# Second index tile loaded and masked ahead of the first norm's statistics, three of its lookup groups ahead of the norm's turns

## What was changed

No instruction is added or removed; their order within each engine changes, and with it that of two loads. The second index tile is loaded ahead of x. VectorE makes its powers and its mask ahead of the first norm's statistics, and the memsets of `step` come ahead of the blank tile. TensorE runs three of the tile's four lookup groups ahead of the norm's turns, where it ran one, and none between turns and gates. Further swaps follow through the whole program on all engines but the loads; of those only the ones nearest to the text are shown.

```diff
@@ sync
             load_first(1)
+            load_idx(1)
             load_x(0)
-            load_idx(1)
             load_idx(2)
@@ scalar
             gate_tanh(1, 1, 0)
+            decay(0, 0)
+            lookup_high(1)
             gate_tanh(0, 0, 0)
-            decay(0, 0)
+            decay_square(1, 0)
             gate_tanh(0, 1, 0)
-            lookup_high(1)
-            decay_square(1, 0)
             multiplier(0)
@@ vector
             groups()
+            byte_steps()
             clear_blank()
             table_parts()
             gate_bias()
             table_spread(0)
             first_powers(0, 0)
             first_powers(0, 1)
-            byte_steps()
             first_masks(0)
...
             first_masks(1)
+            powers(1, 0)
+            powers(1, 1)
+            masks(1)
             ln_stats(1, 0)
             ln_stats(1, 1)
+            ln_mean(1, 0)
+            ln_mean(1, 1)
             softplus(3)
-            ln_mean(1, 0)
+            ln_var(1, 0)
             softplus(4)
-            ln_mean(1, 1)
             softplus(5)
-            ln_var(1, 0)
-            powers(1, 0)
-            powers(1, 1)
+            powers(2, 0)
             softplus(6)
-            masks(1)
             softplus(7)
             ln_shift(1, 0)
             softplus(8)
@@
+            lookup_low(1)
+            powers(4, 1)
+            clamp_square(0)
             gated_x(0)
-            powers(4, 1)
-            lookup_low(1)
-            clamp_square(0)
+            powers(5, 0)
             ln_var(1, 1)
             masks(4)
             normalized_x(0)
             lookup_low(2)
+            powers(5, 1)
+            recurrence(0, 0)
+            ln_shift(1, 1)
             ln_norm_even(1, 1)
-            ln_shift(1, 1)
-            powers(5, 0)
-            recurrence(0, 0)
             recurrence(1, 0)
-            powers(5, 1)
+            masks(5)
             lookup_low(3)
             add_to_x(1, 0)
-            masks(5)
@@
             ln_stats(3, 2)
+            ln_stats(3, 3)
             p_norm(0, 0)
             p_norm(0, 1)
-            ln_stats(3, 3)
@@ tensor
             lookup(1, 0)
+            lookup(1, 1)
+            lookup(1, 2)
             ln_turn(1, 0)
             ln_turn(1, 1)
-            lookup(1, 1)
             gate(1, 0)
             gate(0, 0)
-            lookup(1, 2)
             lookup(1, 3)
@@
             ln_turn(1, 2)
             ln_turn(1, 3)
+            lookup(4, 2)
             turn_back(0)
-            lookup(4, 2)
             gate(0, 1)
@@
             lookup(7, 0)
-            ternary_sum(1, 0)
             lookup(7, 1)
@@
             f_up(3, 0)
+            ternary_sum(1, 0)
             f_up(4, 0)
@@
             weighted(0)
+            ternary_sum(3, 1)
             ln_turn(3, 2)
             ln_turn(3, 3)
-            ternary_sum(3, 1)
             attended(0)
```

More of the change, by code:

```diff
@@ L423, in _ @@
             t_sum_up(6, 0)
+            t_pow(0)
             t_sum_up(1, 1)
             t_sum_up(2, 1)
-            t_pow(0)
             t_sum_up(3, 1)
@@ L578, in _ @@
             gate_tanh(1, 0, 1)
+            gate_tanh(1, 1, 1)
             decay_square(0, 1)
@@ L581, in _ @@
             ln_norm_odd(2, 0)
+            lookup_high(5)
             ternary_mean(0, 1)
-            lookup_high(5)
+            decay(0, 1)
             ln_copy(2, 0)
-            gate_tanh(1, 1, 1)
+            decay_square(1, 1)
             ternary_abs(1)
-            decay_square(1, 1)
-            decay(0, 1)
             lookup_high(6)
@@ L592, in _ @@
             multiplier(1)
-            clear_gap()
+            f_high(0, 0)
             ternary_sign(0)
-            f_high(0, 0)
             lookup_high(7)
             f_silu(1, 0)
+            clear_gap()
             lookup_high(8)
+            f_silu(2, 0)
+            f_high(1, 0)
             ternary_sign(1)
-            f_silu(2, 0)
             ternary_mean(1, 0)
             f_silu(3, 0)
-            f_high(1, 0)
+            f_high(2, 0)
             f_silu(4, 0)
-            f_high(2, 0)
+            f_high(3, 0)
             ln_norm_odd(2, 1)
-            f_high(3, 0)
             f_high(4, 0)
@@ L619, in _ @@
             ternary_mean(2, 0)
+            ternary_sign(2)
             f_high(1, 1)
-            ternary_sign(2)
             ln_norm_odd(3, 0)
             f_silu(3, 1)
+            f_high(2, 1)
             ln_copy(3, 0)
             f_silu(4, 1)
-            f_high(2, 1)
+            ternary_mean(2, 1)
             f_high(3, 1)
-            ternary_mean(2, 1)
+            ternary_out(1)
             f_high(4, 1)
-            ternary_out(1)
             qk_even(0)
             f_silu(5, 1)
+            f_high(5, 1)
             ternary_abs(3)
-            f_high(5, 1)
             s_exp(0, 0)
@@ L637, in _ @@
             ternary_out(2)
+            v_copy(0)
             ternary_mean(3, 0)
-            v_copy(0)
             ln_norm_odd(3, 1)
@@ L644, in _ @@
             ternary_sign(3)
+            ternary_sign(4)
+            qk_even(1)
             ternary_abs(4)
-            qk_even(1)
-            ternary_sign(4)
             ternary_out(3)
             v_copy(1)
+            ln_norm_odd(4, 0)
             ternary_mean(4, 0)
-            ln_norm_odd(4, 0)
             ln_copy(4, 0)
@@ L657, in _ @@
             ternary_sign(5)
+            t_silu(1, 0)
             t_square(0, 0)
-            t_silu(1, 0)
             t_high(0, 0)
@@ L662, in _ @@
             ternary_abs(5)
-            t_square(1, 0)
             t_silu(2, 0)
             t_high(1, 0)
+            t_square(1, 0)
             ternary_out(4)
@@ L674, in _ @@
             t_high(3, 0)
+            t_high(4, 0)
             t_silu(5, 0)
-            t_high(4, 0)
             ln_norm_odd(4, 1)
@@ L681, in _ @@
             ln_copy(4, 1)
-            t_high(5, 0)
-            t_high(6, 0)
             t_square(6, 0)
             t_silu(7, 0)
+            t_high(5, 0)
+            t_silu(0, 1)
             t_square(7, 0)
-            t_silu(0, 1)
             t_high(0, 1)
+            t_high(6, 0)
+            t_silu(1, 1)
             t_square(0, 1)
-            t_silu(1, 1)
             ternary_out(5)
+            t_square(1, 1)
             t_silu(2, 1)
-            t_square(1, 1)
             t_silu(3, 1)
             t_high(1, 1)
+            t_square(2, 1)
             t_high(2, 1)
             t_high(3, 1)
-            t_square(2, 1)
+            t_square(3, 1)
             t_silu(4, 1)
-            t_square(3, 1)
+            t_high(4, 1)
+            t_square(4, 1)
             t_silu(5, 1)
-            t_high(4, 1)
             t_high(7, 0)
-            t_square(4, 1)
             t_silu(6, 1)
+            t_high(5, 1)
             t_square(5, 1)
@@ L708, in _ @@
             t_silu(7, 1)
-            t_high(5, 1)
             t_square(7, 1)
@@ L984, in _ @@
             ln_stats(1, 3)
-            powers(2, 0)
             powers(2, 1)
+            powers(3, 0)
             ln_mean(1, 2)
             ln_mean(1, 3)
-            powers(3, 0)
             masks(2)
@@ L1001, in _ @@
             lookup_low(2)
+            powers(5, 1)
+            recurrence(0, 0)
+            ln_shift(1, 1)
             ln_norm_even(1, 1)
-            ln_shift(1, 1)
-            powers(5, 0)
-            recurrence(0, 0)
             recurrence(1, 0)
-            powers(5, 1)
+            masks(5)
             lookup_low(3)
             add_to_x(1, 0)
-            masks(5)
+            powers(6, 0)
             ln_stats(2, 0)
@@ L1016, in _ @@
             ln_var(2, 0)
-            powers(6, 0)
             lookup_low(4)
@@ L1022, in _ @@
             masks(6)
+            ternary_clamp(0)
             lookup_low(5)
-            ternary_clamp(0)
+            ln_low(2, 0)
             powers(7, 0)
-            ln_low(2, 0)
+            clamp_square(1)
             powers(7, 1)
+            masks(7)
+            lookup_low(6)
+            powers(8, 0)
             ternary_cut(0)
-            masks(7)
-            powers(8, 0)
-            clamp_square(1)
             f_mult(0, 0)
-            lookup_low(6)
             powers(8, 1)
@@ L1038, in _ @@
             f_low(0, 0)
+            lookup_low(7)
             recurrence(1, 1)
             ternary_signed(0)
-            lookup_low(7)
             f_mult(1, 0)
             lookup_low(8)
+            add_to_x(1, 1)
             ternary_hat(0)
-            add_to_x(1, 1)
             ln_stats(2, 2)
+            f_mult(2, 0)
             ln_mean(2, 2)
-            f_mult(2, 0)
             ln_stats(2, 3)
+            ternary_sub(0)
             ln_mean(2, 3)
-            ternary_sub(0)
             ln_var(2, 1)
@@ L1057, in _ @@
             f_low(2, 0)
+            f_low(3, 0)
             f_mult(4, 0)
             ternary_add(0)
-            f_low(3, 0)
             ln_low(2, 1)
@@ L1064, in _ @@
             f_low(4, 0)
-            ternary_cut(1)
-            ternary_signed(1)
```

(64 more changed lines are left out.)

## The computation

```python
def reference(...):
    x = L0_attn_x
    x = x + _L0_attn_ref(_layernorm(x, axis=-1), ...)  # gates: block-diagonal 16x16; h = a * h + gated x over time
    x = x + _L0_ffn_ref(_layernorm(x, axis=-1), lut, gate_idx, up_idx, down_idx)
    x = x + _L1_attn_ref(_layernorm(x, axis=-1), Wq, Wk, Wv, Wo)  # attention over features, 256 x 256 scores
    x = x + _L1_ffn_ref(_layernorm(x, axis=-1), w_gate_up, w_proj)
    return x

def _L0_attn_ref(x, a_param, ig_w, ig_b, ag_w, ag_b):
    gate_x = sigmoid(block_diagonal_linear(x, ig_w, ig_b))
    gate_a = sigmoid(block_diagonal_linear(x, ag_w, ag_b))
    log_a = -8.0 * gate_a * softplus(a_param)
    multiplier = sqrt(1.0 - exp(2.0 * log_a))  # 1 at the first step
    normalized_x = x * gate_x * multiplier
    # scan over time: h = exp(log_a) * h + normalized_x

def _L0_ffn_ref(x, lut, gate_idx, up_idx, down_idx):
    # every weight is lut[idx], a table of 16 values
    h = silu(x @ lut[gate_idx].T) * (x @ lut[up_idx].T)
    return h @ lut[down_idx].T

def _L1_ffn_ref(x, w_gate_up, w_proj):
    # ternary_quant: per group of 64 weights, sign times the mean of the magnitudes where over half of it
    gate, up = split(x @ ternary_quant(w_gate_up).T)
    return rms_norm(silu(gate) * up) @ ternary_quant(w_proj).T
```

## The kernel as it stood

| What | Value |
|---|---|
| time, median of 3 runs | 124.13 us (124.04 to 124.53) |
| the profiled execution's own time | 124.21 us |
| its span (slowest core, core 7) | 122.7 us |
| granted TensorE clock, mean | 1.00 on core 7, 0.997 at least on the others |
| TensorE matmul busy | 115.2 us (94%) |
| VectorE busy | 99.8 us (81%) |
| ScalarE busy | 87.3 us (71%) |
| GpSimd busy | 29.5 us (24%) |
| first warm-up product starts | 2.15 us |
| first lookup starts | 8.26 us |
| first norm's statistics start | 8.36 us |
| powers of the second tile | 9.57 us, 0.76 us long |
| power of the variance (GpSimd) | 9.74 us, 0.81 us long |
| second sequence's turns of the first norm | 24.34 us |

### Profiler output for the unedited kernel

One profiled execution on the slowest core, in us unless ns is written; L12 is line 12 of the kernel. 1 busy time (PEld: TensorE's weight loads), 2 busy tenths in 40 slices (PEclk: granted clock), 3 DMA queues, 4 the chain that ended last, 5 costly groups with the idle time before them and its releaser, 6 DMA issues.

```text
span 122.7 us, 2859 instructions; the slowest of 8 cores (121.5 to 122.7 us)
## 1 busy us (share of the span) xinstructions
PE 115.2 (94%) x1051; PEld 88.1 (72%) x1051; DVE 99.8 (81%) x251; ACT 87.3 (71%) x172; POOL 29.5 (24%) x55
## 2 busy tenths in 40 slices
PE   2998899999999999999999999999969999999990
PEld 1346455664475679998995788666669999999990
DVE  2599999999697999999867698199587999976661
ACT  4102699939899995786379568687799999678720
POOL 6508603303000000320220002201300456327720
PEclk9999999999999999999999999999999999999999
DMA  3986099994000000023006001500430000000022
GB/s 38 160 214 232 18 70 206 288 160 56 0 0 5 3 0 5 0 32 53 0 3 74 17 0 17 71 0 0 45 46 0 0 0 0 3 5 0 0 86 88
DMA packets 5950, 6.12 MB, mean 50 GB/s; under 512 B 560, under 2 KB 5168, under 8 KB 5936
## 3 DMA queue, kind: packets, MB, share of 16 engines
q1 hardware_dynamic: 3792, 4.36, 13.6%
q0 software_dynamic: 2144, 1.57, 12.1%
HBM read 6.98 MB, written 0.52 MB: 61 GB/s over the span
## 4 chain that ended last, share of the span: by engine, by line
PE 82%; DVE 10%; DMA 3%; issue 1%; POOL 1%; ACT 0%; SPq 0%; DVEq 0%
PE bank L1202 57%; PE bank L1251 17%; PE bank L1219 3%; DMA idx<-first_idx 3%; PE bank L1303 2%; PE bank L1382 1%; DVE mask L847 1%; DVE xr L946 1%; DVE xn L812 1%; DVE power L833 1%; PE bank L1270 1%; DVE power L823 1%; POOL ln_rs L389 1%; DVE mask L840 1%; DVE n_lo L816 1%
## 5 line engine op out<-in xcount | busy, mean ns | idle before, releaser
L1251 PE MATMUL bank<-mask,table 128*32 128x512 fp8e4 (+1 forms) x384 | 22.4, 376 | 0.5 <-DVE mask L847 0.5
L389 POOL TENSOR_TENSOR ln_rs<-ln_ve,minus_half 128x2 f32<-128x2 f32 x8 | 7.0, 880 | 53.6 <-DVE ln_ve L802 53.5
L1251 PEld LDWEIGHTS bank<-mask,table 128*32 128x32 bf16 x384 | 10.6, 95 | 10.1 <-issue 1.9
L1202 PE MATMUL bank<-n_hi,tw 128*128 128x256 f32 x64 | 16.7, 296 | 1.2 <-DVE n_lo L816 1.2
L1202 PE MATMUL bank<-n_lo,tw 128*128 128x256 f32 x64 | 15.8, 282 | 0.0
L394 POOL TENSOR_TENSOR t_acc<-t_acc,t_sq 128x256 f32<-128x256 f32 x12 | 10.2, 848 | 18.2 <-ACT t_sq L552 17.8
L1202 PEld LDWEIGHTS bank<-n_hi,tw 128*128 128x128 f32 x64 | 12.2, 191 | 1.8 <-DVE n_lo L816 1.8
L1202 PE MATMUL bank<-n_hi,fw_hi 128*128 128x256 f32 x44 | 13.2, 301 | 0.0
L1202 PE MATMUL bank<-n_hi,fw_lo 128*128 128x256 f32 x44 | 12.4, 282 | 0.0
L1202 PE MATMUL bank<-n_lo,fw_hi 128*128 128x256 f32 x44 | 12.4, 282 | 0.0
L1202 PEld LDWEIGHTS bank<-n_lo,tw 128*128 128x128 f32 x64 | 12.2, 191 | 0.1
(11 more groups left out here) (142 smaller groups left out, 310.3 us busy)
## 6 DMA issues: line engine op xcount, KB each, us to landing
q_b<-w_gu POOLq DMA_DIRECT2D x4, 256.0 KB, 6.0
idx<-gu_idx SPq DMA_DIRECT2D x3, 256.0 KB, 6.7
idx<-dn_idx SPq DMA_DIRECT2D x3, 256.0 KB, 4.8
xr<-L_attn_x SPq DMA_DIRECT2D x2, 256.0 KB, 6.1
q_b<-w_pr POOLq DMA_DIRECT2D x2, 256.0 KB, 4.5
out<-xr SPq DMA_DIRECT2D x4, 128.0 KB, 1.9
idx<-gr_idx SPq DMA_DIRECT2D x2, 192.0 KB, 3.5
idx<-first_idx SPq DMA_DIRECT2D x2, 128.0 KB, 3.4
```

The source lines that it names most:

```text
L389: g.tensor_tensor(rs[k][:, tiles(b)], ve[k][:, tiles(b)], minus_half[:], ALU.pow)._wait_ge(ln_ve[k], b + 1).then_inc(ln_rs[k], 1)
L1202: ins = mm(place, l, r, start=first and begins, stop=last and i == len(terms) - 1, skip_group_check=True)
L1251: last = mm(lookup_bank(l)[j * QUAD:(j + 1) * QUAD, :], table[:, e, k, :], hit[:, j, 0:w, e], start=(e, k) == (0, 0), stop=(e, k) == (GROU ...
```

## A guess before measuring

TensorE was taken to bound the kernel, working 115.2 of 122.7 us. Later gates +0.65, one more lookup group done -0.67 and a moved ternary sum -0.2 gave about -0.2 us: likeliest 123.9 us, range 123.1 to 125.0.

## Measured

Change in run time: +0.49%.

The changed kernel took 124.86 us (median of 9; 124.62 to 125.56) against 124.33 us for the kernel before in the same comparison (median of 9; 124.04 to 124.79). The ratio is 1.0049, with an interval of 1.0031 to 1.0067: slower by 0.5 to 0.6 us. The forecast was 123.9 us, faster by a little; the time lies inside the range that was given, but on the other side of the kernel before.

The account below looks back on a forecast made before the run.

Parts of the forecast that it names:

- The other swaps I take as neutral.: Reorderings beyond the front and one ternary sum, through the rest of the program: claimed to cost or gain nothing.
- The warm-up would start 0.4 us later: Kernel start: four small memsets (0.37 us) precede the blank tile, so warm-up products and first lookups start 0.4 us later.
- The gates would start at 15.0 us: End of the front: GpSimd's gate blocks (2.75 us) end near 15.0, so gates start there instead of 14.39, +0.65 us.
- A ternary sum of 0.21 us would go into an idle stretch: Before the third norm's late turns: a ternary sum moves into TensorE's idle stretch there, -0.2 us.
- So about 0.2 us would be gained: Whole kernel: front about even, ternary sum -0.2, other swaps neutral; total about -0.2 us.
- 0.65 less 0.67 less 0.2: Whole sum: gates later +0.65 us, one more lookup group done before them -0.67, ternary sum moved -0.2.
- The strongest way to the other side: Second sequence's turns, 24.3 us: later gates delay the scan, TensorE waits 0.6 to 1 us; 125.0 us; no own chance.

## Afterwards

### Why the prediction was wrong

The main cause of the measured loss is the second output tile's late store. The change moved `result(1)`, the last step of the second output tile, behind the second sequence's variance, which stands behind TensorE's last sums. Its store of 128 KB was issued at 118.78 us instead of 117.50 and met the last two, issued at 119.78 and 120.25; before, the DMA engines had been idle from 119 to 120 us. Moved alone in the kernel before, that one instruction cost 0.36% (interval 0.16% to 0.57%), about 0.45 us; put back in the changed kernel, it left 1.0009 of the time before (interval 0.9987 to 1.0032); and without the second store, everything else unchanged, the changed kernel took 124.53 us against 125.07 with it. That is 0.54 us. How a store that comes near others makes the end longer stays open: with the instruction put back, five of eight cores of one execution had a long last issue too.

- **"The other swaps I take as neutral."** This is the step that failed. The prediction summed the front and one ternary sum and put the rest of the reordering, the tail included, at nothing without a reason. The late store alone measured 0.45 to 0.54 us. In the tail nothing hides a delay: TensorE has ended, and the span ends when the last store lands. The rows to look at were those of the stores: issues at 117.50 and 119.81 us, with a stretch of empty DMA engines between.
- **The warm-up would start 0.4 us later, and the first lookups with it.** The prediction named this cost but did not put it into its sum. The warm-up did start at 2.54 instead of 2.15 us. But the mean first lookup stood at 7.84 us in both kernels, and the kernel before with only these memsets moved took 0.9986 of its time. The term left out VectorE's side: the memsets had stood between the first indices and the mask, and without them the gates followed the indices' powers by 8.90 us instead of 9.30 (core 0).
- **The gates would start at 15.0 us, behind the gate blocks.** The sum had +0.65 us for this, where its own numbers (15.0 less 14.39) give 0.61. They started at 14.50 on core 7, the slowest, behind ScalarE's copy of the turned tokens (a wait of 0.7 us). The variance's power ahead of the blocks came 1.19 us later (10.93 against 9.74), not about 1.6; the blocks took 1.78 us, not 2.75, and were done at 13.39 us. The front was therefore not even but ahead on that core: gates 0.11 us later with 0.67 us more work done. Of this lead 0.17 us were left at the second sequence's turns, as TensorE now waited for a low part from VectorE on the way there.
- **A ternary sum of 0.21 us would go into an idle stretch.** It stands there now, just ahead of the third norm's late turns. But no gain shows: the mean lead was 0.28 us at the third norm's first turns (62.65 against 62.93 us), ahead of this sum, and 0.19 us at the fourth norm's (87.32 against 87.51 us), behind it. The lead had come up before, between 31 and 51 us, where another ternary sum moved out of the lookups.
- **So about 0.2 us would be gained.** The forecast sum was 0.65 less 0.67 less 0.2. The lead did not last, and even without the second store the changed kernel was 0.26 us slower than the kernel before (124.53 against 124.27 us), not 0.2 us faster. At the sums of squares it shrank from 0.37 to 0.04 us on core 7, where ScalarE's last square started 0.33 us later than before. Which of ScalarE's swaps did this was not tried apart; that TensorE waits there for the square is read from the two traces and not shown by a run.
- **The strongest way to the other side** was a wait of 0.6 to 1 us at the second sequence's first turns, for 125.0 us. That the time came near it is chance: those turns started at 24.17 us on core 7, 0.17 us earlier than before, and the loss arose at the other end of the program.

Without the second store the changed kernel is still 0.16% slower (interval 0.05% to 0.28%), though the mean span over its cores is only 0.06 us longer. The traces show a likely reason. In the kernel before, a late first lookup is caught up in the gaps: its gates started 9.3 us behind the indices' powers on six of eight cores, whether the first lookup came early (7.70 us) or late (8.26); on the other two the indices had come 1 us sooner. With the memsets alone moved, a core whose first lookup started at 8.66 us began its gates at 14.37 and its last product at 119.34. In the changed kernel three lookup groups fill the gaps; a core with the first lookup at 8.67 began its gates at 14.94 and its last product at 119.80, and in the profiled execution of the changed kernel the distance from powers to gates grew with the first lookup from 9.22 us (first lookup at 7.17) to 10.01 us (at 8.80). Cores with an early warm-up gain from the filled gap, the core with the latest warm-up loses, and the slowest of the eight is what is timed. This was read from traces alone; no run tells it apart. The reordering of the front without the later swaps was not run either, so what it is worth by itself stays open.

### What to carry to other kernels

Read a reordering from its last lines as well as from its first: behind the last product there is nothing to hide a delay, and an output tile that is done early should be stored early, so that the DMA engines are idle when the last stores are issued. No swap is neutral until its place has been looked at. Two things more come from traces alone. A small product that moved out of a run of lookups shortened that run by 0.5 us and cost 0.23 us at its new place. And work put into a gap ahead of a stage takes away the slack that absorbed a late start; with eight cores the latest one is timed, so look at the spread over the cores, not only at one.

### What the runs showed of the hardware

- Stores of 128 KB that are issued near one another took longer, on whichever queue. In the kernel before, the second to fourth stores landed 1.73 to 2.19 us behind their issue and no issue took over 0.80 us. With all four issued within 1.5 us of one another, the second to fourth took 2.05 to 2.86 us on all eight cores. With the second store alone late, landings went up to 2.9 us and issues up to 1.34 us in the changed kernel, and up to 3.1 and 1.73 us in the kernel before with that one move; with that store on ScalarE's queue there was still a landing of 2.7 us. The Trainium skill, DMA: Bandwidth & Descriptors, section "Latency and other measured facts", says that a lighter load on HBM makes the fixed cost of a DMA smaller; no run here tells apart the load of the own core and of the other seven. One run does not fit: the changed kernel with `result(1)` put back, whose second store was issued about 2.1 us ahead of the third, showed last issues of 1.0 to 1.5 us on five cores and landings up to 3.0 us. This stays unexplained.
- TensorE's first products of 512 columns start 0.43 us apart, which is the 1.2 GHz level, though the granted clock reads 1.00. When they change to 0.21 us varied from core to core of one execution, so that the 15 products took from 4.69 to 6.33 us in the changed kernel; the first lookups spread from 7.17 to 8.80 us by that alone. The Trainium skill, TensorE: Matmul & The Clock Gate, section "Part 1: The HAM clock gate", says that the point of transition varies by ±500 ns from run to run, with where the first matmul falls in a window that does not start with the kernel. A spread shows here as well, but it is wider, 1.6 us over the eight cores of one execution; what it hangs on no run here shows.
